# Grouped attention's turn between two halves: the sums, the next residual and the norm put in another order

## The edit

The three sums that VectorE adds to the residual are taken out of `norm(0)`: VectorE makes them in step 9, after that step's first `o_low`. The copies of half 1's residual into `ps_y` go from VectorE to ScalarE, which makes them in step 9 after its first `o_high`, once the three sums are out. What is left of `norm(0)`, and GpSimd's part of it, goes behind step 10. Steps 9 and 10 are therefore written out on every engine, and the loop of half 1 begins one round later.

```diff
@@ -1181,8 +1181,10 @@
                 first = G1 * half
                 work(first, 0)
                 if half == 1:
+                    work(first + 1, 1)
+                    work(first + 2, 0)
                     norm(0)
-                with pool.Fori(0, G1 // 2 - 1) as it:
+                with pool.Fori(half, G1 // 2 - 1) as it:
                     for e in range(2):
                         work(first + 2 * it + 1 + e, 1 - e)
                 work(first + G1 - 1, 1, half == 0, half == 0)
@@ -1228,7 +1230,13 @@
                     nc.scalar.activation(v02[e][0][:], v0[:, bass.ds(g, 1), :].rearrange("p a n -> p (a n)"),
                                          ACT.Copy).then_inc(v0_hi, 1)
 
-            def work(n, e, half, before=True, after=True, next_x=False):
+            def residual(half):
+                act.wait_ge(res_sb, T)
+                for s in range(S):
+                    last = nc.scalar.activation(ps_y[:, s, :], tile(half, s), ACT.Copy)
+                last.then_inc(y_start, 1)
+
+            def work(n, e, half, before=True, after=True, next_x=False, turn=False):
                 act.wait_ge(kv_ps, 2 * n + 1)
                 nc.scalar.activation(kv[:, e, 0:2, :, :].rearrange("p s a d -> p (s a d)"), ps_p[:, 0, :],
                                      ACT.Copy).then_inc(kv_sb, 1)
@@ -1239,6 +1247,8 @@
                 for s in range(1, S):
                     if before:
                         o_high(n - 1, s)
+                    if turn and s == 1:
+                        residual(1)
                     if after:
                         gw.q_high(act, n + 1, 1 - e, s - 1)
                     p_high(n, e, s - 1)
@@ -1264,7 +1274,9 @@
                 work(first, 0, half, before=half == 1)
                 if half == 1:
                     first_sum(0)
-                with act.Fori(0, G1 // 2 - 1) as it:
+                    work(first + 1, 1, half, turn=True)
+                    work(first + 2, 0, half)
+                with act.Fori(half, G1 // 2 - 1) as it:
                     for e in range(2):
                         work(first + 2 * it + 1 + e, 1 - e, half)
                 work(first + G1 - 1, 1, half, after=half == 0, next_x=half == 0)
@@ -1334,21 +1346,20 @@
                     dve.wait_ge(wsum_sb, 3 * n + j - 1)
                     nc.vector.tensor_tensor(wsum[:], wsum[:], p_raw[:, j, :], ALU.add).then_inc(wsum_sb, 1)
 
-            def residual(half):
-                for s in range(S):
-                    last = nc.vector.tensor_copy(ps_y[:, s, :], tile(half, s))
-                last.then_inc(y_start, 1)
-
             def weighted(out, e, t, s0):
 
                 n = T - s0 + 1
                 v = spread(spread(kv[:, e, t - 1, 1, :], 1, QG), 1, n)
                 return nc.vector.tensor_tensor(out, v, spread(pr[:, s0 - 1:T, t, :], 3, DH1), ALU.mult)
 
-            def work(n, e, half, before=True, next_x=False):
+            def work(n, e, half, before=True, next_x=False, turn=False):
                 values0(n, e, half, n - G1 * half)
                 if before:
                     o_low(n - 1, 1)
+                if turn:
+                    dve.wait_ge(y0_sb, 1)
+                    for s in range(1, S):
+                        add_first(0, s)
                 for i in range(T):
                     products(n, e, i)
                     if before and i < 2:
@@ -1379,12 +1390,16 @@
                 if next_x:
                     d_low(1)
 
+            def add_first(half, s):
+                dve.wait_ge(y_ps, S * G1 * (half + 1) - S + s + 1)
+                nc.vector.tensor_tensor(tile(half, s), ps_y[:, s, :], tile(half, 0), ALU.add).then_inc(res_sb, 1)
+
             def norm(half):
                 dve.wait_ge(y0_sb, half + 1)
                 for i, (new, pair) in enumerate((((1, 2), (1, 2)), ((3,), (0, 3)))):
-                    for s in new:
-                        dve.wait_ge(y_ps, S * G1 * (half + 1) - S + s + 1)
-                        nc.vector.tensor_tensor(tile(half, s), ps_y[:, s, :], tile(half, 0), ALU.add).then_inc(res_sb, 1)
+                    if half == 1:
+                        for s in new:
+                            add_first(1, s)
                     dve.wait_ge(res_sb, T * half + new[-1])
                     layer_norm_tiles(nc, own, lambda: dve.wait_ge(rstd_sb, 2 * half + i + 1), tmp,
                                      [tile(half, s) for s in pair], [tile(half, s) for s in pair], var_sb)
@@ -1398,13 +1413,14 @@
                 first = G1 * half
                 work(first, 0, half, before=half == 1)
                 if half == 1:
+                    work(first + 1, 1, half, turn=True)
+                    work(first + 2, 0, half)
                     norm(0)
-                    residual(1)
-                with dve.Fori(0, G1 // 2 - 1) as it:
-                    own.enter(it, 6)
+                with dve.Fori(half, G1 // 2 - 1) as it:
+                    own.enter(it - half, 6)
                     for e in range(2):
                         work(first + 2 * it + 1 + e, 1 - e, half)
-                    own.leave(G1 // 2 - 1)
+                    own.leave(G1 // 2 - 1 - half)
                 work(first + G1 - 1, 1, half, next_x=half == 0)
             for s in range(1, S):
                 o_low(STEPS - 1, s)
@@ -1528,7 +1544,10 @@
                 first = G1 * half
                 pe.wait_ge(dt_lo, KC * half + KC)
                 work(first, 0, half, 0, before=half == 1)
-                with pe.Fori(0, G1 // 2 - 1) as it:
+                if half == 1:
+                    work(first + 1, 1, half, half)
+                    work(first + 2, 0, half, half)
+                with pe.Fori(half, G1 // 2 - 1) as it:
                     for e in range(2):
                         work(first + 2 * it + 1 + e, 1 - e, half, half)
                 work(first + G1 - 1, 1, half, half, next_x=half == 0)
```

## The program it belongs to

```python
qkv = jnp.einsum('sbh,ph->sbp', tokens, weight_qkv).reshape(S, B, 8, 4 + 2, 128)
q, k, v = ...                                   # k and v repeated for the 4 heads of a group
scores = jnp.einsum('bhsd,bhtd->bhst', q, k) * scale
attn = jax.nn.softmax(jnp.where(causal, scores, min), axis=-1)
out = jnp.einsum('bhst,bhtd->bhsd', attn, v)    # -> (S, B, 32 * 128)
x = _layernorm(x + jnp.einsum('sbe,he->sbh', out, weight_proj), axis=-1)
```

## Where the time went without the edit

| | |
|---|---|
| median of 3 executions | 965.5 us (965.25 to 965.81) |
| the profiled execution | 963.52 us, span 961.8 us |
| granted TensorE clock, mean over the span | 0.966 |
| busy TensorE / its weight loads | 861.1 us (90%) / 711.8 us (74%) |
| busy VectorE / ScalarE / GpSimd | 714.3 (74%) / 427.2 (44%) / 378.2 us (39%) |
| DMA | 73.49 MB, mean 76 GB/s |

### Its profile

How to read it: one execution, slowest core, us unless ns; L and a number is a source line. 1 busy time by engine, 2 the same in 40 slices (tenths; PEclk the granted TensorE clock), 3 DMA queues, 4 the chain that set the end, 5 groups by cost and what they waited for, 6 DMA issues and landing times. The chain is left out here.

```text
span 961.8 us, 14005 instructions
## 1 busy us (share of the span) xinstructions
PE 861.1 (90%) x4848; PEld 711.8 (74%) x4848; DVE 714.3 (74%) x1008; ACT 427.2 (44%) x1078; POOL 378.2 (39%) x264
## 2 busy tenths in 40 slices
PE   4688989885999998999978999999897799999977
PEld 4466767663788886888757888888786688888765
DVE  6978888885654448444455988888868989999856
ACT  3789899892433333333332333333432233343220
POOL 1445354453110000000326665555545565556243
PEclk9999999998999999999979999999899799999989
DMA  7000000000132323332211332232313133331002
GB/s 277 23 23 1 24 0 0 1 1 1 56 112 91 95 95 104 115 110 97 87 66 66 110 111 108 109 109 109 110 44 110 67 111 119 132 119 44 1 11 88
DMA packets 19863, 73.49 MB, mean 76 GB/s; under 512 B 3824, under 2 KB 3824, under 8 KB 15856
## 3 DMA queue, kind: packets, MB, share of 16 engines
q1 hardware_dynamic: 19824, 72.99, 21.8%
HBM read 70.88 MB, written 2.10 MB: 76 GB/s over the span
## 5 line engine op out<-in xcount | busy, mean ns | idle before, releaser
L376 POOL TENSOR_TENSOR a_p<-a_p,a_rinv 128x1024 f32<-128x1024 f32 x64 | 94.6, 1499 | 121.7 <-DVE a_rinv L545 121.7
L145 POOL TENSOR_TENSOR a_wq0l<-a_q_raw,a_wq0h 128x768 fp32r<-128x768 f32 x32 | 63.6, 2000 | 163.6 <-ACT a_wq0h L140 163.6
L416 ACT ACTIVATE a_p<-a_sc,a_nmax 128x256 f32<-128x256 f32 (+1 forms) x256 | 112.9, 450 | 15.9 <-DVE a_nmax L539 13.1
L145 POOL TENSOR_TENSOR a_wq1l<-a_q_raw,a_wq1h 128x768 fp32r<-128x768 f32 x32 | 64.3, 2022 | 79.6 <-ACT a_wq1h L140 79.6
L973 DVE SCALAR_TENSOR_TENSOR f_gated<-f_th,f_ps_g 128x512 f32<-128x512 f32 x28 | 19.2, 687 | 96.6 <-ACT f_th L899 96.6
L1289 DVE TENSOR_TENSOR early<-a_ps_p,early 128x1536 f32<-128x1536 f32 (+2 forms) x48 | 58.6, 1220 | 20.9 <-PE a_ps_p L222 19.2
L899 ACT ACTIVATE f_th<-f_ps_g 128x512 f32<-128x512 f32 x28 | 16.8, 598 | 118.7 <-PE f_ps_u L222 118.7
L702 PE MATMUL a_ps_t<-ident,a_p 128*128 128x128 f32 x384 | 55.6, 282 | 5.1 <-ACT a_pt_k L441 4.4
L1296 DVE TENSOR_REDUCE a_sc<-early 128x12 f32<-128x1536 f32 (+2 forms) x48 | 58.2, 1212 | 0.6
L702 PEld LDWEIGHTS a_ps_t<-ident,a_p 128*128 128x128 f32 x384 | 43.6, 143 | 17.5 <-issue 10.6
L1203 ACT ACTIVATE a_oth<-a_ps_t 128x512 fp32r<-128x512 f32 x46 | 27.7, 601 | 58.2 <-PE a_ps_t L1487 58.2
(11 more groups left out here) (327 smaller groups left out, 2899.6 us busy)
## 6 DMA issues: line engine op xcount, KB each, us to landing
a_q_raw<-wqkv SPq DMA_DIRECT2D x15, 1536.0 KB, 6.3
a_p_raw<-wproj SPq DMA_DIRECT2D x16, 1024.0 KB, 4.8
gu_raw<-ffn SPq DMA_DIRECT2D x28, 512.0 KB, 4.1
early<-ffn SPq DMA_DIRECT2D x28, 256.0 KB, 2.7
a_xs<-hidden SPq DMA_DIRECT2D x4, 512.0 KB, 3.5
x<-hidden SPq DMA_DIRECT2D x1, 2048.0 KB, 13.3
out<-l_y SPq DMA_DIRECT2D x8, 256.0 KB, 2.2
a_q_raw<-wqkv SPq DMA_DIRECT2D x4, 384.0 KB, 3.6
```

The costliest lines, as they stand in the source:

```text
L145: self.nc.gpsimd.tensor_tensor(self.wq2[e][1][:, kc, :], self.q_raw[:, kc, :], self.wq2[e][0][:, kc, :].bitcast(F32), ALU.subtract).then_i ...
L376: nc.gpsimd.tensor_tensor(p[:, c % 2, :, :], p[:, c % 2, :, :], spread(rinv[:, c % 2, t, :], 2, p.shape[-1]), ALU.mult).then_inc(done, 1)
L416: last = nc.scalar.activation(p[:, c % 2, j, :], s[:, c % 2, j, :], ACT.Exp, bias=nmax[:, c % 2, j:j + 1], accum_out=rsum[:, c % 2, t, j:j ...
```

## Forecast, written ahead of the run

TensorE was taken to set the pace within half 1's steps, except at the turn, where it waits for VectorE's 13.1 us stretch. Terms: -4.4 + 2.6 = -1.8 us from 965.5, forecast 963.8 us, range 961.4 to 965.7.

## Timing with the edit

The kernel needs nearly the same time, 0.34% less.

The changed kernel took 964.56 us, the median of 18 runs (960.55 to 965.64); the kernel before, run beside it, took 967.26 us (18 runs, 964.2 to 969.34). The ratio over all these runs is 0.9966, with a 95% interval of 0.9954 to 0.9978: faster by 3.3 us, or by 2.1 to 4.4 us (the two medians alone are 2.7 us apart).

A forecast was written before the change was run, and what follows sets the result against it.

The forecast's parts named there:

- The stall is moved and cut, not removed: At the turn: sums and copies leave VectorE's 13.1 us stretch, but the norm's remaining 8.8 us still stands before step 11.
- the norm behind step 10 makes TensorE wait about 8 us: Before step 11's first o_low: about 8.8 us of norm remains, and TensorE waits there some 8 us.
- 4.4 us of sums and copies leave the serial stretch: VectorE's stretch before step 9: sums (1.28 + 0.69 us) and copies (about 2.4 us) go, some 4.4 us.
- 2.6 us come back in step 9: Step 9: ScalarE's second o_high comes about 743, two us late; VectorE and TensorE wait about 2.5 us, summed as +2.6.
- Together -1.8 us: Whole kernel: -4.4 + 2.6 = -1.8 us, counted from the median of 965.5 us.
- TensorE loses clock afterwards, as it does now: After the wait in step 11: TensorE again loses clock, as in step 9 before (mean granted 0.86); no term in the sum.
- a kept clock: After the shorter wait: if TensorE keeps its clock, the time falls to the range's lower end, 961.4 us.
- The way to the slower side: Step 9's clock falls (about 2 us), norm meets GpSimd's splits more (1 to 1.5 us): near 967 us; no own chance.

## Review

### Why the prediction was right, and where it was too small

The main cause: VectorE's uninterrupted stretch of 13.1 us at the turn, for which TensorE waited 12.1 us, became one of 8.7 us with a wait of 8.0, and TensorE came back from the shorter wait with 2.6 instead of 5.6 us at half clock (granted clock 0.50, the lower of its two levels); the sums and the residual, taken out of the stretch, cost 2.4 us in step 9. Counted on TensorE, its waits fell from 12.1 to 10.2 us in all, by 1.9, and half clock cost it 1.4 instead of 2.7 us. From step 8 to step 12 of this attention (one step per group of heads) the kernel gained 3.0 us (106.6 to 103.6 us, and 106.6 to 103.5 in second traces); the timed gain is 3.3 us, 2.1 to 4.4.

- *The stall is moved and cut, not removed; the norm behind step 10 makes TensorE wait about 8 us.* Right: it waited 8.00 us. With half 0's norm left out, steps 8 to 11 fell by 9.6 us. Stretches of 13.1 us (before), 10.8 us (only the copies given to ScalarE) and 9.0 us (the change: 8.7, and 0.37 for which VectorE idles behind the norm) gave waits of 12.1, 9.7 and 8.0 us: at step 9 and at step 11 alike, TensorE has a head start of 2.1 us of work when VectorE's stretch begins, and comes back 1.0 us after its end, behind VectorE's next `o_low` (the low part of a transposed tile, for which TensorE's next transposes wait). So only about 1 us of such a stretch is covered, the norm's included.
- *4.4 us of sums and copies leave the serial stretch.* Right: TensorE's long wait fell from 12.09 to 8.00 us and the longest step from 34.67 to 30.59, both by 4.1; the rest is VectorE's new 0.37 us of idling.
- *2.6 us come back in step 9, because ScalarE copies the second transposed tile late, behind the residual.* As a sum right: VectorE waited 2.33 us and TensorE 2.21, and steps 8 and 9 lost 2.4 us against undisturbed ones. As a cause it was only half of it. With ScalarE's residual moved behind that second copy VectorE's wait went, but steps 8 to 11 gained just 0.3 us, since VectorE's own instructions became 2.6 us longer beside GpSimd's; it was then busy for 23.6 of step 9's 24.4 us.
- *Together -1.8 us.* These terms measured -4.1 + 2.4 = -1.7 us.
- *TensorE loses clock afterwards, as it does now.* This is the term that was mis-sized. I took the loss as equal on both sides and gave it no place in the sum. On TensorE, from one transpose to the same one a step later, the step behind the long wait took 25.58 us before and 24.25 after, against 22.87 undisturbed: 2.7 us lost, then 1.4. That is another -1.3 us, and with it the sum is -3.0, as measured. The forecast had a kept clock only as the case that would lead to the low end of its range; what happened lies between, half clock again, but for 2.6 us instead of 5.6.
- *The way to the slower side, that the short new wait also lowers the clock.* It didn't: the granted clock was 1.00 over step 9, with the wait of 2.2 us in it. The same rival had the norm meet more of GpSimd's weight splits; the norm's two scalings took 1.00 and 2.47 us in both kernels, so it did not become longer.

The forecast of 1.8 us was below the measured interval, in the right direction. That 964.56 us lies so near the forecast time of 963.8 (its own sum gives 963.7) is partly luck: it started from a median of 965.5 in three runs, and the 18 runs beside the change gave 967.26, so a start that was too low offset a gain that was too small. What it didn't see at all is that the two halves of the change are alternatives. With the copies given to ScalarE and nothing split, steps 8 to 11 took 103.8 us; with the turn split and VectorE still copying, 103.5; with both, 103.6. Once the sums and copies stand behind step 9's first `o_low`, VectorE either copies for 2.47 us or waits 2.33 us for ScalarE's copies. What remains open is how the length of the half clock follows from the wait: it is measured at four lengths of a long wait only, and one of 7.6 us kept it for 3.0 us, a little longer than 8.0 us did.

### What to carry to other kernels

A stretch that one engine does while another waits is worth what it costs the waiting engine, less that engine's head start (net of what must still be done before it resumes), plus the clock that it loses by waiting. Moving the stretch elsewhere, where the head start is the same, gained nothing here; shortening it did, and by more than its length, as the clock came back sooner (not at every length: a wait shorter by another 0.4 us kept half clock 0.4 us longer). Before two remedies for the same stall are added up, run each alone: here each gave about all of it. And a wait taken off an engine that has little slack left can come back as longer instructions, when they now run beside another engine's: here 2.3 us of waiting became 2.6 us of longer instructions.

### What the runs showed of the hardware

- TensorE's half clock after a wait repeats: 12.09 us of waiting gave 5.57 us of it (5.58 in a second trace), 9.73 us about 4.7, 8.0 us 2.59 in three traces, 7.61 us 3.02; waits of 2.2 and 1.9 us gave none. In the four traces with 7.6 to 8.0 us, wait and half clock together came to 10.6 us each time; why is open.
- A short VectorE instruction can be held for most of a GpSimd one. The 128 x 128 subtraction with both inputs in SBUF took 0.28 us in the changed kernel, where it began 0.1 us before GpSimd's split, and 1.91 us where it began 0.5 us after one, ending within 0.2 us of it. The score products, with one input in PSUM, kept their 1.75 us in these steps, beside GpSimd's splits too. The Trainium skill, SBUF — State Buffer, in its section on the two separate sides, says that a VectorE instruction with two SBUF inputs and a GpSimd instruction that reads SBUF exclude each other for their whole length, the one that starts first going first. By that rule the delay turns on which of them begins first, and these traces agree.
